# The first stage of a four-layer kernel: one transfer for the points, two for x, another order of the first products, of the ranks and of the last scaling

### What is the reference?

```python
# layer 0
out = relu(group_norm(conv(x, w1), ...))                  # 256 -> 64 channels, 1x1
om = conv(out, w_off, pad=1) + b_off                      # offsets and mask of 9 taps
v = bilinear_sample(out, grid_y + ky + off_y, grid_x + kx + off_x) * sigmoid(mask)
out = relu(group_norm(einsum(v, w2)))                     # 3x3, deformed
x = relu(group_norm(conv(out, w3)) + x)                   # 64 -> 256 channels
# in front of layer 1's scan, for each of 2 heads
w = (a * z + b) / (c * z + d + 1e-06)                     # z: the 256 pixels' points
perm = argsort(real(w) + 1.3 * imag(w))
```

### What was edited?

Four edits. The weights `mobius` and the points `z` come in one transfer instead of two. x comes in two transfers, one for images 0 and 2 and one for images 1 and 3, each with its semaphore. conv1 is issued in front of the turned scores, and waits for the half of x that it reads. `rank`, and so the one-hots on GpSimd that wait for it, moves from behind sampling piece 0 to behind piece 5. Of the last eight tiles of h VectorE writes five and ScalarE three.

```diff
@@ -123,8 +123,9 @@
 
 
     def __init__(self, sb, sem, k):
-        self.mobius = sb("mobius", [P, 4, HEADS])
-        self.z = sb("z_own", [P, 2, NT])
+        self.points = sb("points", [P, 4 * HEADS + 2 * NT])
+        self.mobius = self.points[:, 0:4 * HEADS].rearrange("p (v h) -> p v h", h=HEADS)
+        self.z = self.points[:, 4 * HEADS:].rearrange("p (r t) -> p r t", t=NT)
         self.before = sb("before", [P, NT, N])
         self.iota = sb("iota_n", [P, N])
         self.det = sb("det", [P, 4, HEADS])
@@ -149,8 +150,7 @@
         self.steps = 0
 
     def load_points(self, act, k):
-        act.dma_start(self.mobius[:], k.dram["mobius"]).then_inc(self.s_in, 16)
-        act.dma_start(self.z[:], k.dram["z"]).then_inc(self.s_in, 16)
+        act.dma_start(self.points[:], k.dram["points"]).then_inc(self.s_in, 16)
 
     def load_tables(self, sp, k):
         sp.dma_start(self.before[:], k.dram["before"]).then_inc(self.s_tables, 16)
@@ -173,7 +173,7 @@
         num, den, dots, cross, norm = self.num, self.den, self.dots, self.cross, self.norm
         wide = [P, HEADS, NT]
         both = [P, 2, HEADS, NT]
-        dve.wait_ge(self.s_in, 16 * 2)
+        dve.wait_ge(self.s_in, 16)
         self.step(dve, dve.tensor_tensor(det[:, 0, :], mobius[:, 0, :], mobius[:, 3, :], ALU.mult))
         self.step(dve, dve.tensor_tensor(det[:, 1, :], mobius[:, 1, :], mobius[:, 2, :], ALU.mult))
         self.step(dve, dve.tensor_tensor(det[:, 2, :], det[:, 0, :], det[:, 1, :], ALU.subtract))
@@ -181,10 +181,10 @@
         self.step(dve, dve.tensor_scalar(det[:, 3, :], det[:, 3, :], 0.001, None, ALU.max))
         dve.wait_ge(self.s_root, 1)
         self.step(dve, dve.reciprocal(det[:, 2, :], det[:, 0, :]))
-        self.step(dve, dve.tensor_tensor(mob[:], mobius[:], det[:, 2, :].unsqueeze(1).broadcast_to([P, 4, HEADS]), ALU.mult))
+        self.step(dve, dve.tensor_tensor(mob[:], mobius, det[:, 2, :].unsqueeze(1).broadcast_to([P, 4, HEADS]), ALU.mult))
         self.step(dve, dve.tensor_scalar(det[:, 1, :], mob[:, 3, :], 1e-6, None, ALU.add))
         a, bb, c, dd = (v.unsqueeze(2).broadcast_to(wide) for v in (mob[:, 0, :], mob[:, 1, :], mob[:, 2, :], det[:, 1, :]))
-        points = self.z[:].unsqueeze(2).broadcast_to(both)
+        points = self.z.unsqueeze(2).broadcast_to(both)
         dve.tensor_tensor(num[:], points, a.unsqueeze(1).broadcast_to(both), ALU.mult).then_inc(self.s_mob, 1)
         self.steps += 1
         self.step(dve, dve.tensor_tensor(den[:], points, c.unsqueeze(1).broadcast_to(both), ALU.mult))
@@ -303,7 +303,7 @@
         g3 = GroupNorm("gn3", sb, sem, P, CT * B, 1e-5)
         g4 = GroupNorm("gn4", sb, sem, P, CT * B, 1e-5)
 
-        s_x = sem("x_loaded")
+        s_x = [sem("x_of_first_images_loaded"), sem("x_of_last_images_loaded")]
         s_w1 = sem("w1_loaded")
         s_ident = sem("identity_loaded")
         s_gn = sem("gn64_and_pair_loaded")
@@ -349,6 +349,7 @@
         HALF = TAPS * CB // 2
         PAIR_LOADS = 2 * KT
         FIRST_ORDER = (0, 2, 4, 1, 3, 5)
+        BY_VECTOR = (0, 2, 4, 6, 7)
         MIX_AFTER = {2: 4, 4: 5, 6: 6, 7: 7}
 
         def turned_square(q, n):
@@ -365,7 +366,9 @@
         @block.sync
         def _(sp):
             sp.dma_start(w1[:], k.dram["w1"]).then_inc(s_w1, 16)
-            sp.dma_start(x[:], k.dram["x"]).then_inc(s_x, 16)
+            for i in range(PAIRS):
+                sp.dma_start(x[:].rearrange("p t b n -> p (t b) n")[:, i::PAIRS, :],
+                             k.dram["x"].rearrange("p t b n -> p (t b) n")[:, i::PAIRS, :]).then_inc(s_x[i], 16)
             for dst, src in ((pair, k.dram["pair"]), (gn64, k.dram["gn64"])):
                 sp.dma_start(dst[:], src).then_inc(s_gn, 16)
             for dst, src in ((w_off, k.dram["w_off"]), (b_off, k.dram["b_off"]), (fold, k.dram["fold"])):
@@ -462,7 +465,6 @@
             order.below(dve, psum[:, SCORE_BANK, :], 1)
             mask_hats(0)
             sampling(0)
-            order.rank(dve)
             distances(2)
             mask_hats(1)
             sampling(1)
@@ -481,6 +483,7 @@
             mask_hats(5)
             statistics(0)
             sampling(5)
+            order.rank(dve)
             statistics(1)
             g2.partition_moments(dve)
             g2.variance(dve, psum[:, 4, 0:2 * PAIRS])
@@ -516,7 +519,7 @@
             g4.variance(dve, psum[:, 5, 0:2 * CT * B])
             g4.affine(dve)
             dve.wait_ge(g4.s_affine, g4.READY)
-            for i in range(0, CT * B, 2):
+            for i in BY_VECTOR:
                 dve.tensor_scalar(k.h[:].rearrange("p t b n -> p (t b) n")[:, i, :],
                                   k.x1[:].rearrange("p t b n -> p (t b) n")[:, i, :],
                                   g4.scale[:, i:i + 1], g4.shift[:, i:i + 1], ALU.mult, ALU.add).then_inc(s_h1, 1)
@@ -583,7 +586,9 @@
                                bias=g3.shift[:, i:i + 1]).then_inc(s_x1, 1)
             g4.deviation(act)
             act.wait_ge(g4.s_affine, g4.READY)
-            for i in range(1, CT * B, 2):
+            for i in range(CT * B):
+                if i in BY_VECTOR:
+                    continue
                 act.activation(k.h[:].rearrange("p t b n -> p (t b) n")[:, i, :],
                                k.x1[:].rearrange("p t b n -> p (t b) n")[:, i, :], ACT.Identity,
                                bias=g4.shift[:, i:i + 1], scale=g4.scale[:, i:i + 1]).then_inc(s_h1, 1)
@@ -596,15 +601,15 @@
             pe.wait_ge(s_w1, 16)
             for _ in range(8):
                 pe.matmul(psum[0:CB, SPARE_BANK, 0:CT * CB], w1[:, 0, :], w1[:].rearrange("p t c -> p (t c)"), start=True, stop=True)
-            pe.wait_ge(s_ident, 16)
-            order.spread(pe, psum[:, SCORE_BANK, :], k.ident_sb[:])
-            pe.wait_ge(s_x, 16)
             for i in range(PAIRS):
+                pe.wait_ge(s_x[i], 16)
                 for t in range(CT):
                     for h, channels in enumerate((lower, upper)):
                         last = pe.matmul(psum[channels, y_banks + i, 0:N], w1[:, t, :], x[:, t, PAIRS * h + i, :],
                                          start=(t == 0), stop=(t == CT - 1), tile_position=(0, channels.start))
                 last.then_inc(s_c1, 1)
+            pe.wait_ge(s_ident, 16)
+            order.spread(pe, psum[:, SCORE_BANK, :], k.ident_sb[:])
             square_identity(pe, k, psum[:, SPARE_BANK, :], 4)
             pe.wait_ge(s_gn, 16 * 2)
             g1.group_mean(pe, psum[:, 4, 0:2 * PAIRS], pair[:])
@@ -2524,11 +2529,11 @@
     a["w_dbc"] = tiles(l1["dbc_w"].T)
     for name, key in (("a_log", "A_log"), ("d_skip", "Dparam"), ("b_dbc", "dbc_b"), ("b_out", "out_proj_b")):
         a[name] = np.tile(l1[key].reshape(1, -1), (P, 1))
-    a["mobius"] = np.tile(l1["mobius"].T.reshape(1, 4, HEADS), (P, 1, 1))
     a["w_out"] = tiles(l1["out_proj_w"].T)
     side = np.linspace(-1.0, 1.0, HW, dtype=np.float32)
     points = np.stack([np.tile(side, HW), np.repeat(side, HW)])
-    a["z"] = points.reshape(2, NT, P).transpose(2, 0, 1)
+    own = points.reshape(2, NT, P).transpose(2, 0, 1).reshape(P, 2 * NT)
+    a["points"] = np.concatenate([np.tile(l1["mobius"].T.reshape(1, 4 * HEADS), (P, 1)), own], 1)
     a["before"] = (np.arange(N) < n.T[:, :, None]).astype(np.float32)
     a["iota_n"] = np.tile(np.arange(N, dtype=np.float32), (P, 1))
     order = np.arange(P)
```

### What does the profiler show before the change?

One profiled execution on the slowest core, in us unless ns is written; L12 is line 12 of the kernel. 1 busy time (PEld: TensorE's weight loads), 2 busy tenths in 40 slices (PEclk: granted clock), 3 DMA queues, 4 the chain that ended last, 5 costly groups with the idle time before them and its releaser, 6 DMA issues. The chain is left out here.

```text
span 877.9 us, 18052 instructions
## 1 busy us (share of the span) xinstructions
PE 745.7 (85%) x6502; PEld 411.7 (47%) x6502; DVE 568.0 (65%) x1288; ACT 479.4 (55%) x635; POOL 286.6 (33%) x247
## 2 busy tenths in 40 slices
PE   6896889997878875799996687786689999999992
PEld 4665654466445544344442444554534444444441
DVE  3966488868756727576762765564676776767753
ACT  1564535422445552577773244453377877878771
POOL 0400046521110000355542203341234444666640
PEclk8998899999989996699999796899699999999996
DMA  6000620001343107111112436851613366322214
GB/s 195 1 1 1 275 85 0 1 0 56 91 136 89 49 3 247 31 38 49 38 44 67 133 100 200 234 174 33 229 37 116 103 243 220 135 68 68 63 55 156
DMA packets 55054, 84.79 MB, mean 97 GB/s; under 512 B 10516, under 2 KB 46612, under 8 KB 51764
## 3 DMA queue, kind: packets, MB, share of 16 engines
q1 hardware_dynamic: 47464, 66.91, 24.0%
q0 software_dynamic: 7072, 16.66, 5.8%
q10 hardware_dynamic: 432, 0.07, 0.0%
HBM read 58.58 MB, written 12.32 MB: 81 GB/s over the span
## 5 line engine op out<-in xcount | busy, mean ns | idle before, releaser
L2408 PE MATMUL psum<-ring,f_x_t 128*32 x432 | 199.5, 605 | 1.2 <-DVE f_x_t L2205 1.2
L2412 PE MATMUL psum<-f_w_up,f_x_t 128*32 128x512 f32 x864 | 199.8, 605 | 0.0
L2211 DVE COPY f_w_up<-ring 128x2048 f32 x108 | 131.6, 1220 | 9.8 <-issue 8.7
L2308 ACT ACTIVATE f_w_down<-ring 128x1024 f32 x108 | 108.2, 1055 | 0.0
L2433 PE MATMUL psum<-ring,f_gated_t 128*32 x432 | 102.1, 379 | 1.7 <-issue 1.7
L2437 PE MATMUL psum<-f_w_down,f_gated_t 128*32 128x256 f32 x1296 | 102.8, 379 | 0.0
L2412 PE MATMUL psum<-h,f_x_t 128*32 128x512 f32 x216 | 100.0, 607 | 0.0
L2412 PE MATMUL psum<-x,f_x_t 128*32 128x512 f32 x216 | 99.5, 604 | 0.0
L2408 PEld LDWEIGHTS psum<-ring,f_x_t 128*32 128x32 f32 x432 | 43.7, 111 | 110.6 <-issue 110.6
L2102 POOL DMA_INDIRECT rows_out<-f_y,f_to_row x36 | 64.3, 1785 | 90.4 <-DVE f_y L2227 51.9
L2093 POOL DMA_INDIRECT f_xs<-rows_in,f_from_row x54 | 73.0, 1351 | 38.2 <-PE psum L2396 17.3
(11 more groups left out here) (303 smaller groups left out, 1580.8 us busy)
## 6 DMA issues: line engine op xcount, KB each, us to landing
ring<-in_f_experts SPq DMA_DIRECT2D x24, 1536.0 KB, 7.5
a_stack_q<-a_parts SPq DMA_DIRECT2D x96, 64.0 KB, 2.0
a_stack_k<-a_parts SPq DMA_DIRECT2D x96, 64.0 KB, 2.0
rows_in<-h SPq DMA_DIRECT2D x4, 1024.0 KB, 12.4
ring<-rows_out SPq DMA_DIRECT2D x8, 512.0 KB, 5.5
earlier_y<-f_y POOLq DMA_DIRECT2D x18, 128.0 KB
f_earlier_y<-earlier_y POOLq DMA_DIRECT2D x18, 128.0 KB
ring<-in_a_wqkv SPq DMA_DIRECT2D x2, 768.0 KB, 4.3
```

Source lines behind the costliest of these rows:

```text
L2211: dve.tensor_copy(w_up[tile, q % 2], k.ring[:, bass.ds(at[tile - 1], 2 * CT * CHUNK)]).then_inc(s_uv, 1)
L2308: act.activation(w_down[:, tile - 1, q % 2, :], k.ring[:, bass.ds(at[tile - 2] + 2 * CT * CHUNK, CHUNK // P * C)], ACT.Copy).then_inc(s_da, 1)
L2408: pe.matmul(psum[0:QUARTER, 2 * b + side, :], x_t[:, b, t, 0:QUARTER], k.ring[:, bass.ds(at + start, CHUNK)], start=first, stop=final, til ...
L2412: last = pe.matmul(psum[rows, 2 * b + side, :], x_t[:, b, t, rows], w_up[tile, b][:, start:start + CHUNK], start=first, stop=final, tile_p ...
```

### How fast was the old version?

| What | Value |
|---|---|
| Time before, median of 3 (873.79 to 880.44) | 877.66 us |
| The profiled execution's own time | 879.61 us |
| Its span in the profile | 877.9 us |
| TensorE busy, VectorE, ScalarE, GpSimd over the span | 85%, 65%, 55%, 33% |
| Granted TensorE clock, mean over the span | 0.927 |
| Granted clock from 0 to 10, 10 to 20, 20 to 80, 80 to 90 us | 0.98, 0.68, 1.00, 0.66 |
| TensorE busy in the same stretches | 3.6, 8.4, 54.7, 5.8 us |
| Transfer of x_in, 1024 KB, issued at 1.26 us | 5.3 us to landing |
| First instruction of the next block | 93.9 us |

### Faster or slower?

The kernel now needs 1.1% less time.

| | Before | After |
|---|---|---|
| Median, 4 runs each | 875.84 us (873.79 to 880.44) | 866.14 us (864.40 to 867.92) |
| Ratio, 95% interval | | 0.9888 [0.9845, 0.9931] |
| Span of the profiled execution | 877.9 us | 863.8 us |
| Mean granted TensorE clock over the span | 0.927 | 0.942 |
| Image activation of group norm 1 starts | 18.82 us | 12.74 us |

The change made the kernel 9.7 us faster by the medians. The first block, where all four edits lie, ends 7.82 us earlier in these two profiles. The kernel before had a median of 877.66 us over three runs when the prediction was made; a fourth run brings it to 875.84 us.

What follows compares the result with a forecast made beforehand. The prediction took the first 94 us as a chain of dependent steps beginning with a transfer. Its terms, 5.8 + 1.1 + 0.35 = 7.2 us (0.8%), gave 870.5 us, range 866 to 875.5.

Steps and rivals of the forecast that it cites:

- Term one: Start of the first block: conv1, put in front, starts at 6.33 us and ends 5.4 us earlier; 5.8 us taken.
- Term two: First block: rank holds VectorE 1.22 us before distances ScalarE needs, TensorE then waits 2.35 us; moving it gives 1.1 us.
- Term three: The last scaling goes from 2.08 us to five tiles of 0.345 us on VectorE, saving 0.35 us.
- its one large risk: Shifted blocks behind the first fall into low clock some 14 us more, costing 7 us or over, ending at 879 us.

### Why the prediction came out right, and where it was off

The prediction was 870.5 us, in a range of 866 to 875.5, by a sum of 7.2 us saved in the first block. The measured median was 866.1 us, at the lower edge, 9.7 us faster than before. The sum was right for the first block, its largest term was put down to half of its cause, and the clock behind the first block was treated as a risk only. The median itself lies 4.4 us under the forecast; 1.8 of these are the base, which was 877.66 us when the prediction was made and is 875.84 us with a fourth run. That it still fell inside the range is partly luck.

**The main cause.** The points (the `mobius` weights and z), which the first scores need, land early enough that neither conv1 nor its statistics wait for them any more. By this the image, which group norm 1 writes, starts 6.08 us earlier (12.74 instead of 18.82 us). With 1.2 us from the rank and, as what is left, 0.5 us from the last scaling and the clock around it, the first block ends 7.82 us earlier (the next one starts at 86.09 instead of 93.91 us). The prediction had 5.8, 1.1 and 0.35 us. A second profile of the changed kernel has the next block at 86.68 us, 7.23 us earlier.

**Term one, size.** The step was that conv1 starts right behind the warm-up products, that its end moves by 5.4 us, and by up to 6.2 us if the clock rises inside it. It did: the clock rose at 8.7 us, conv1 ended at 9.36 instead of 15.43 us, the turned scores took 0.65 us instead of 1.08, and the image was ready to be written at 12.74 instead of 18.82 us.

**Term one, cause.** The prediction said that what held conv1 is its place behind the turned scores. That is half of it. With the points in one transfer alone and conv1 still in its old place, the image starts at 13.48 us, 5.34 of the 6.08 us (3.80 of them since everything starts earlier, 1.53 since conv1 ran mostly at the full clock, 2.15 us instead of 3.68, where before the clock had fallen while TensorE stood idle for 4.40 us); with conv1 moved alone it starts at 14.46 us, 4.36 of them. The two savings overlap, since both take away the same wait for the points: z, a transfer of 2 KB, landed 5.5 us after its issue, and everything stood behind it, conv1 through TensorE's order and the statistics through VectorE's. Each edit alone leaves the other way open, and the second one adds only 0.7 to 1.7 us.

**Why z was late.** It was issued together with x (at 1.25 and 1.26 us) and landed with it, after 5.5 us: its 128 pieces of 16 bytes started to move one by one between 3.27 and 6.20 us, among x's 128 rows of 8 KB, which started between 2.32 and 5.88 us. The Trainium skill, "DMA: Bandwidth & Descriptors", section "Queues, rings and completion order", says that a DMA engine serves the queues in turn, one whole packet of several descriptors at a time; the trace agrees that the queues take turns, but shows the turns after single rows of x, since z's pieces are spread over x's whole time. With x moved in pieces of 1 KB, still in one transfer, z landed after 1.8 us. There z did not need a turn: the issue of x took 0.69 instead of 0.42 us, x's first piece started at 2.74 us, and z's last at 2.60. Whether the small pieces or the later start of x would free z alone is not separated. So x in two transfers, which also moves in 1 KB pieces, had an effect that the prediction did not see. In the changed kernel it is not needed any more: the points go out in one transfer at 0.81 us, 0.46 us ahead of x, and land after 2.1 us; with x in one transfer again they land after 2.2 us and the block starts at 85.97 us, no later. The first of the two small loads of the kernel before, issued at 0.81 us as well, landed after 2.0 us. So the merged load is early because all of it goes out ahead of x; the two loads kept apart but both issued ahead of x were not run, and would tell whether merging matters at all.

**Term two.** The rank sum held VectorE for 1.22 us in front of distances that ScalarE needs before its next copies. Moved alone it took TensorE's wait from 2.35 to 1.22 us and the block start from 93.91 to 92.68 us, 1.23 us for 1.1 predicted. What was missed: a wait of TensorE of 2.35 us was followed by 3.4 us of low clock in four of the seven kernels that had it, and the block was then some 1.3 us longer (from the image to the next block's start 76.3 to 76.6 us in three of them, instead of 75.1). In the seven kernels with a wait of 1.22 us or less no such stretch followed. The kernel before did not show it in its profiled run; where it happens, the move is worth 2.5 us by this sum, an estimate. That the wait causes the fall is likely from these 14 profiles, not proven.

**Term three.** The last scaling went from 2.08 us on ScalarE to 1.70 us on VectorE: 0.38 us, and 0.35 us from its start to the next block (2.86 instead of 3.21 us), for 0.35 predicted.

**Beyond the sum.** The profiled executions differ by 14.1 us, and 6.3 us of them lie behind the first block, in unchanged instructions. Over the 14 profiles of this study that remainder ran from 774 to 786 us, and the time that it spent at the low clock from 87 to 120 us; the two go together, by 0.32 us for each microsecond of low clock (correlation 0.90). The two profiles differ by 20.1 us of low clock, which makes 6.5 us. So the 6.3 us are of the size that the clock explains, and nothing shows that the clock goes with the change: the seven profiles of the changed kernel and its variants and the seven of the kernel before and its variants have the same mean remainder within 0.1 us, and the changed kernel itself had 93.9 us of low clock in one profile and 118.1 us in another. The prediction named the clock as its one large risk, towards a slower kernel, and priced 14 us of low clock at 7 us; by the slope above they cost 4.5 us. In the two profiles it went the other way, by luck. Whether the medians hold a part that comes with the change stays open: two comparisons gave ratios of 0.9888 and 0.9892, 9.7 and 9.8 us, the block start accounts for 7.2 to 7.8 us (0.991 to 0.992), and both intervals hold either.

**The chances.** Faster by over 1% was given 0.28 and came, at 0.9888, by a margin smaller than the interval. Within 1%, the likelier outcome by the forecast (0.69), is not excluded. The four runs of the kernel before alone spread over 6.7 us, 873.8 to 880.4 us, beside an effect of 9.7 us.

### What carries over to other kernels?

- Where the first compute waits for a small transfer, look at the landing time of that transfer beside its neighbours: a 2 KB load that lands with the 1 MB load beside it is held by it. One merged small transfer that goes out ahead of the large one freed it here, and so did the large one in smaller pieces, which started later.
- When two orders in a row hide the same late input, each edit alone gives most of the gain and the sum of both is far from additive; give the cause by undoing each alone.
- Read the effect of a small edit from a fixed mark in the trace, such as the start of the next block, and keep the remainder and its clock apart: here two profiles of the changed kernel put the shift at 7.8 and 7.2 us, while six whole runs of it differed by 8 us.

### What did the runs show that was not expected?

- The one-hots on GpSimd (four comparisons of 128x256) took 6.19 us beside VectorE's sampling products and 3.66 us while VectorE stood idle, and the four small `keep` comparisons 3.04 and 0.79 us. VectorE's products were slowed too: one piece took 3.92 us beside them and 3.56 us without, one masking 1.19 and 0.35 us.
- The clock rose at different times over the same first instructions: at 8.7 us in one profile of the changed kernel and at 7.4 in another, and with only the rank put back far behind them at 6.0 us, so that the turned scores behind conv1 began at 9.29, 8.92 and 8.21 us. The Trainium skill, "TensorE: Matmul & The Clock Gate", Part 1, says that the number of products at the low clock at a kernel's start changes from run to run; the traces agree. The trace's clock record begins with the first rise, and what lies ahead of it counts as full clock in a mean: with the points in one transfer alone, the turned scores took 1.08 us at 6.93 us, ahead of the first record at 8.4 us, just as long as in the recorded low stretch of the kernel before. So the granted clock of 0.98 over the first 10 us of the kernel before does not say that its warm-up products ran at the full clock.
- x in 1 KB pieces took 6.5 us to land instead of 5.3, and the second half of x in two transfers held TensorE until 8.1 us with six warm-up products: 1 KB pieces cost the large transfer itself.
